# A 64-row contraction in place of an 8-row one for the step sizes of a state-space layer

### What does this kernel compute?

```python
DT_RANK = math.ceil(D_MODEL / 16)          # 8
x_dbl = jnp.einsum('btd,ed->bte', x_conv, W_x)
dt_low = x_dbl[..., :DT_RANK]
B_ssm = x_dbl[..., DT_RANK:DT_RANK + D_STATE]
C_ssm = x_dbl[..., DT_RANK + D_STATE:]
dt = jax.nn.softplus(jnp.einsum('btr,dr->btd', dt_low, W_dt) + b_dt)
A = -jnp.exp(A_log)
dA = jnp.exp(dt[..., None] * A)
dBx = dt[..., None] * B_ssm[:, :, None, :] * x_conv[..., None]
...
y = jnp.einsum('btdn,btn->btd', h, C_ssm)
```

### What does the change do?

The product's two operands become rows 0 to 63 of `low`, in place of rows 32 to 39. The weights come from memory as 64 rows, with zeros where no low-rank row stands, so that B, C and the zero rows add nothing. Number, order and waits of the instructions stay.

```diff
-    ("wdt_t", (DTR, DI)), ...
+    ("wdt_t", (64, DI)), ...
...
-        rank_sb = low[32:32 + DTR, 0:TOK]
-        wdt_t = low[32:32 + DTR, TOK:TOK + DI]
+        rank_sb = low[0:64, 0:TOK]
+        wdt_t = low[0:64, TOK:TOK + DI]
...
-        "wdt_t": f["L1_attn_W_dt"].T,
+        "wdt_t": np.concatenate([np.zeros((2 * NS, DI), one), f["L1_attn_W_dt"].T, np.zeros((64 - 2 * NS - DTR, DI), one)]),
```

More of the change, by code:

```diff
@@ L61 @@
     ("conv_w", (P, NH * KC)), ("conv_b", (P, NH)), ("wx_all", (P, NH * P)),
-    ("wdt_t", (DTR, DI)), ("b_dt", (P, NH)), ("a_log", (P, FETCHES * SG)), ("d_par", (P, NH)),
+    ("wdt_t", (64, DI)), ("b_dt", (P, NH)), ("a_log", (P, FETCHES * SG)), ("d_par", (P, NH)),
     ("wout_t", (P, NH * D)), ("ffn_w_t", (P, D)), ("ffn_a1", (P, D)), ("ffn_a2", (P, D)), ("ffn_b", (P, 1)),
@@ L2038 @@
         "win_t": f["L1_attn_W_in"].T, "conv_w": halves(f["L1_attn_conv_w"][:, 0, :]), "conv_b": halves(f["L1_attn_conv_b"][:, None]),
-        "wx_all": halves(np.concatenate([w_x[DTR:].T, w_x[:DTR].T, np.zeros((DI, P - 2 * NS - DTR), one)], 1)), "wdt_t": f["L1_attn_W_dt"].T,
+        "wx_all": halves(np.concatenate([w_x[DTR:].T, w_x[:DTR].T, np.zeros((DI, P - 2 * NS - DTR), one)], 1)), "wdt_t": np.concatenate([np.zeros((2 * NS, DI), one), f["L1_attn_W_dt"].T, np.zeros((64 - 2 * NS - DTR, DI), one)]),
         "b_dt": halves(f["L1_attn_b_dt"][:, None]),
```

### Where does the old version spend its time?

How to read it: one execution, slowest core, us unless ns; L and a number is a source line. 1 busy time by engine, 2 the same in 40 slices (tenths; PEclk the granted TensorE clock), 3 DMA queues, 4 the chain that set the end, 5 groups by cost and what they waited for, 6 DMA issues and landing times. The chain is left out here.

```text
span 2381.0 us, 41142 instructions
## 1 busy us (share of the span) xinstructions
PE 2050.3 (86%) x11772; PEld 955.8 (40%) x11772; DVE 1844.2 (77%) x3195; ACT 1620.5 (68%) x4159; POOL 1603.4 (67%) x1369
## 2 busy tenths in 40 slices
PE   4789998989999999989999999989898998868443
PEld 2445544444444444444444444444444443323110
DVE  2545668887888878887888878887888868678986
ACT  3666667677777778677777777677777776544452
POOL 1012259696977869696878868696968868577653
PEclk9889999999999999999999999999999999989655
DMA  6645488777868777777979687787778686335451
GB/s 142 121 67 101 83 174 155 148 155 162 159 122 185 145 172 145 157 151 168 149 135 182 137 181 142 157 151 171 137 144 179 130 178 129 108 107 154 112 146 50
DMA packets 534858, 338.88 MB, mean 142 GB/s; under 512 B 353793, under 2 KB 453161, under 8 KB 534185
## 3 DMA queue, kind: packets, MB, share of 16 engines
q1 hardware_dynamic: 534636, 336.25, 68.8%
HBM read 242.30 MB, written 26.74 MB: 113 GB/s over the span
## 5 line engine op out<-in xcount | busy, mean ns | idle before, releaser
L1363 POOL TENSOR_TENSOR work<-work,bc 128x512 f32<-128x512 f32 x512 | 649.5, 1277 | 127.3 <-PE bank L1399 75.6
L1369 DVE TENSOR_TENSOR_SCAN work<-bank,work 128x512 f32<-128x512 f32 x512 | 621.8, 1214 | 130.3 <-ACT bank L1352 102.6
L1376 POOL TENSOR_TENSOR work<-work,bc 128x512 f32<-128x512 f32 x436 | 562.0, 1293 | 100.3 <-DVE work L1369 99.6
L1095 POOL TENSOR_TENSOR zh<-zh,w_bc 128x512 f32<-128x512 f32 x256 | 327.8, 1281 | 385.1 <-DVE zh L1088 377.8
L1352 ACT ACTIVATE bank<-work,neg_a 128x510 f32<-128x510 f32 x512 | 354.4, 693 | 251.7 <-DVE work L1369 236.7
L731 ACT ACTIVATE probs<-bank,nmax 128x256 f32<-128x256 f32 x1024 | 479.2, 482 | 25.3 <-DVE nmax L721 24.7
L721 DVE TENSOR_REDUCE nmax<-bank 128x2 f32<-128x512 f32 x512 | 333.7, 676 | 105.2 <-PE bank L713 105.1
L749 ACT ACTIVATE probs_t<-bank 128x512 f32<-128x512 f32 x512 | 307.4, 600 | 122.1 <-PE bank L775 88.6
L741 PEld LDWEIGHTS bank<-ident,probs 128*128 128x128 f32 x2048 | 251.3, 143 | 269.2 <-issue 195.9
L713 PE MATMUL bank<-ke,q_all 64*64 64x256 f32 x4096 | 290.1, 400 | 65.3 <-DVE zh L1088 47.0
L741 PE MATMUL bank<-ident,probs 128*128 128x128 f32 x2048 | 317.7, 278 | 17.0 <-ACT probs_t L749 16.0
(11 more groups left out here) (170 smaller groups left out, 2312.5 us busy)
## 6 DMA issues: line engine op xcount, KB each, us to landing
work<-dt_rows SPq DMA_DIRECT2D x256, 512.0 KB, 6.5
ke<-low SPq DMA_DIRECT2D x256, 256.0 KB, 5.5
w_bc<-w_rows_d SPq DMA_DIRECT2D x256, 256.0 KB, 5.4
q_all<-q_rows SPq DMA_DIRECT2D x1024, 8.0 KB
bc<-bc_rows SPq DMA_DIRECT2D x64, 256.0 KB, 10.1
x_in<-in_x SPq DMA_DIRECT2D x32, 256.0 KB, 4.9
dt_rows<-step SPq DMA_DIRECT2D x16, 512.0 KB, 2.9
dt_rows<-step SPq DMA_DIRECT2D x32, 256.0 KB, 6.3
```

Of the source, the lines that this page charges most:

```text
L1095: nc.gpsimd.tensor_tensor(zh[:, n % 3, :], zh[:, n % 3, :], w_bc[:, n % WB, :], ALU.mult).then_inc(m_p, 1)
L1363: nc.gpsimd.tensor_tensor(hb[at % HB], ring[n % RING][:, 1, :], bc[:, s, :], ALU.mult).then_inc(s_dbx, 1)
L1369: nc.vector.tensor_tensor_scan(hb[at % HB], decay_bank(p, m)[:, :], hb[at % HB], 0.0, ALU.mult, ALU.add).then_inc(s_h, 1)
L1376: nc.gpsimd.tensor_tensor(hb[at % HB], hb[at % HB], bc[:, SG + batch(m)[2], :], ALU.mult).then_inc(s_hc, 1)
```

### What were the times without the change?

| quantity | value |
|---|---|
| time, median of 3 | 2385.92 us (2379.27 to 2386.84) |
| the profiled execution's own time | 2382.76 us |
| its span | 2381.0 us |
| mean granted TensorE clock | 0.952 of full speed |
| PE busy | 2050.3 us (86%), 11772 matmuls |
| PE weight loads | 955.8 us (40%) |
| DVE busy | 1844.2 us (77%) |
| ACT busy | 1620.5 us (68%) |
| POOL busy | 1603.4 us (67%) |
| DMA | 338.88 MB, mean 142 GB/s |

### Faster or slower?

Change in run time: -0.34%.

| | before | after |
|---|---|---|
| time, median of 13 runs each | 2385.92 us (2379.27 to 2392.71) | 2377.8 us (2369.96 to 2381.29) |
| ratio of the runs | | 0.9966, 95% interval 0.9956 to 0.9976 |
| the profiled execution's own time, and span | 2382.76 us, 2381.0 us | 2379.51 us, 2377.7 us |
| mean granted TensorE clock, profiled execution | 0.952 | 0.956 |

A forecast was written before the change was run, and what follows sets the result against it. TensorE was taken as the busiest engine through most of the run (86% of the span), near full clock. Product saving and load cost summed to between -3.2 and +0.4 us; -0.5 us was taken, giving 2385.5 us, range 2378 to 2391.

The forecast's parts named there:

- Height hardly sets the length: State-space step product: two instructions take 1.12 us on 8 rows, 1.02 us on 128, so 64 rows should change little.
- the 3.2 us that I had allowed at most for shorter products: Step products: 0.1 us saved on each of 32 would give 3.2 us, or 0.13%, part of it lost in softplus waits.
- The 0.1 us by which I held an 8-row pair to be longer than a full one: Step product: 1.12 us against 1.02 us, perhaps from entering a small row group; most should stay with 64 rows.
- The larger load costs 0.4 us at most: Setup: 56 KB more in one load, at 142 GB/s 0.4 us, once, with other loads running beside it.
- Nothing in the trace ties the clock to rows: TensorE's clock: reason to give little weight to any clock effect of more rows; full 128-row products are the rule there.
- The sum: Whole kernel: product saving and load cost together, between -3.2 and +0.4 us, taken as -0.5 us.
- a danger from more rows: Products around: more rows lower the clock, one 60 us slice from 1.0 to 0.8, about 12 us; slower by over 0.3%: 0.06.

### Why was the prediction wrong: the clock fell behind the products on 8 rows?

I forecast no measurable change, 2385.5 us in a range of 2378 to 2391; the kernel took 2377.8 us after 2385.92, 0.34% less (ratio 0.9966, 0.9956 to 0.9976). That is only 0.2 us below the range, but the mechanism was missed, not a decimal. The main cause: in the kernel before, TensorE's granted clock falls from 2.4 to 1.2 GHz behind the second 8-row step product of a pair, in 5 of the first 14 pairs of the profiled execution. In the pair at 1374 us this lost 1.64 us (0.90 in 16 score matmuls, 0.22 in a bias product, 0.50 in a gate product, 0.02 in the step product itself). With 64 rows the clock fell behind none of these products. In the two traces the five intervals from pair to pair that had begun with a fall became 6.7 us shorter together, out of 7.3 us over all pairs.

- **"Height hardly sets the length": right.** Two matmuls take 1.12 us on 64 rows as on 8, and the weight load 186 ns after 184. Of the 3.2 us that I had allowed at most for shorter products nothing came. The 0.1 us by which I held an 8-row pair to be longer than a full one was misread: a pair on 128 rows takes 1.12 us too in the trace of before (line 1100 at 1380.61 us), and with each product issued twice the second one in a row takes 1.02 us on 8 rows as on 64.
- **The larger load costs 0.4 us at most: not contradicted, and too small to be seen.** With the 64-row load and the 8-row product the kernel took 0.9996 of the time of before (0.9981 to 1.001).
- **"Nothing in the trace ties the clock to rows": wrong, and this is the step that failed.** The sum held no term for the clock. The trace of before has one: behind the second step product at 1374.33 us the granted clock reads 0.61 over 3.40 us, and 16 score matmuls take 1.99 us where they otherwise take 1.09. The prediction goes by the timeline of a single pair, at 441 us, which has no fall, although that of the first pair, 308 to 318 us, has one (16 score matmuls in 1.99 us from 314.12 us on). In the page's slices of 60 us each such a short stretch vanishes. The clock was in the prediction only the other way round, as a danger from more rows.
- **What the runs put in its place.** The 64 rows, and not place or load: 8 rows moved to begin at row 0 gave 0.9991 of the time of before (0.9978 to 1.0004), with the falls still there. Doubling the cause multiplied the effect: each step product issued twice took 2429.28 us on 8 rows and 2399.41 us on 64 rows, 29.9 us apart instead of 8.1, with falls in 12 of 14 pairs against none. The weights in the added rows are zeros, so useful arithmetic is not what counts. Over all timed runs the time at less than the full clock (span times one less the mean granted clock) was 116.8 us before and 107.2 us after, 9.6 us less.
- **A published rule, read beside it.** The Trainium skill, page "TensorE: Matmul & The Clock Gate", Part 1, says that the clock has two levels, 1.2 and 2.4 GHz, and is set by how busy the engine has been recently. The two levels agree with this trace: the sixteen score matmuls take 1.99 us against 1.09. Its practical rule, in the section "HAM oscillation — how this bites in real kernels", is to leave no long idle gaps between matmuls; by that rule alone nothing should have fallen here, since TensorE was busy for 3.41 of the 3.60 us in whose last part the first fall begins (granted clock 0.88 over them, 0.62 behind). Where the two differ the measurement decides: a nearly unbroken stream of instructions was not enough here.
- **What stays open.** Whether the number of rows counts or what streams through them: 32 of the 56 added rows carry B and C, which are not zero, against zero weights, and 64 rows with zeros in both operands were not tried. Why the clock falls in one pair and not in the next, although the timelines ahead are alike, was not tested. With 32 rows, the 24 added ones zero in both operands, the falls stay (5 of 14 pairs), and the ratio 0.998 (0.9963 to 0.9996) leaves open whether they are rarer. Nor was it tried whether only one of the two products needs the 64 rows.

### What carries over to other kernels?

Where TensorE is the bound at its upper clock, look behind every product on few rows, in several repetitions and not in one: if the same matmuls take nearly twice as long there now and then, try the contraction over 64 rows, with zero weights in the added ones, when the operands' tile has them anyway. The padding itself was free here (1.12 us for two matmuls either way), and it gave 0.34%. The streamed operand had other values in 32 of the added rows; that rows of zeros in both operands do as well is not shown. A change that leaves every instruction's own length alone can still be worth something through the clock of its neighbours; compare span times (1 - clock) of the two kernels over many runs.

### What did the runs show of the hardware that was not expected?

- The granted clock fell to its lower level while TensorE was busy but for 0.19 us: 3.41 of 3.60 us, and 3.71 of 3.90 us in the kernel with each product twice. Among the products of that time were the step products on 8 rows; with the same number of them on 64 rows, as long and with the same 0.19 us of idle time, it did not fall.
- Zero weights did in the added rows: 56 of the 64 rows of the weights are zero. The streamed operand was not zero in 32 of these rows.
- Thirty-two rows did not do: the falls stayed in 5 of 14 pairs, as in the kernel before.
- A fall costs what runs behind it, not the product: 16 score matmuls 1.99 us instead of 1.09, the step product 1.14 instead of 1.12.
- A matmul of 512 columns with its operands in 64 rows is as long as in 8 (693 and 692 ns by the median), and a weight load hardly longer (186 and 184 ns).
